# Shared expert of a mixture layer: second products by quarters, all four batches ahead of the routed loop

## The diff under test

The second product of the shared expert is no longer taken by token tiles over four quarters, but by quarters over four token tiles: `shared_out(b, j)` adds quarter j of all four tiles into one PSUM tensor (two tiles in each of its two banks), as soon as that quarter's low part is there. Batches alternate between `cps` and `aps`; all first products but batch 0's go to `bps`. In TensorE's order each quarter of second products is followed by one first product of the next batch. Scaling and adding take two tiles per instruction, 512 columns instead of 256. All four batches stand ahead of the routed loop, and the exponentials and probabilities of router batches 2 and 3 behind it. Ahead of the loop TensorE waits for the last scaling of batch 3.

```diff
--- before.py
+++ after.py
@@ -1178,12 +1178,14 @@
         f_sct, f_sum, f_out = sem("f_sct"), sem("f_sum"), sem("f_out")
         f_rt = [sem(f"f_rt{k}") for k in range(B)]
 
-        EARLY = 3
         SIZED_AFTER = 16
 
         def shared_bank(b, j):
 
-            return (aps, bps, bps, dps)[b][:, j % 2, :]
+            return (bps if b else aps)[:, j % 2, :]
+
+        def shared_sums(b):
+            return cps if b % 2 == 0 else aps
 
         UN = 4
         LEAD = range(-4, 4)
@@ -1447,13 +1449,20 @@
                     last = pe.matmul(shared_bank(b, j), t1[:, 0, kt, j * P:(j + 1) * P], v[:, b, kt, :], start=(g == 0), stop=(g == 3))
                 last.then_inc(g_f, 1)
 
-            def shared_out(b, t):
-                i = b * QT + t
-                pe.wait_ge(g_l, (b + 1) * FT)
-                if i > 1:
-                    pe.wait_ge(g_sc, i - 1)
-                for g, (j, v) in enumerate((j, v) for j in range(FT) for v in (uh, ul)):
-                    last = pe.matmul(aps[:, i % 2, 0:D], v[:, j, t * P:(t + 1) * P], t2[:, 0, j, :], start=(g == 0), stop=(g == 2 * FT - 1))
+            def shared_out(b, j):
+
+                pe.wait_ge(g_l, b * FT + j + 1)
+                if j == 0:
+                    if b == 0:
+                        pe.wait_ge(r_ev, 2 * NHALF + 1)
+                    if b == 1:
+                        pe.wait_ge(g_s, FT)
+                    if b > 1:
+                        pe.wait_ge(g_sc, 2 * (b - 1))
+                for t in range(QT):
+                    for v in (uh, ul):
+                        last = pe.matmul(shared_sums(b)[:, t // 2, t % 2 * D:(t % 2 + 1) * D], v[:, j, t * P:(t + 1) * P], t2[:, 0, j, :],
+                                         start=(j == 0 and t % 2 == 0 and v is uh), stop=(j == FT - 1 and v is ul), skip_group_check=True)
                 last.then_inc(g_y, 1)
 
             for t in range(NT):
@@ -1480,15 +1489,13 @@
             shared_in(0, 2)
             weights(17)
             shared_in(0, 3)
-            for b in range(EARLY):
-                if b + 1 < EARLY:
-                    shared_in(b + 1, 0)
-                    shared_in(b + 1, 1)
-                for t in range(QT):
-                    shared_out(b, t)
-                if b + 1 < EARLY:
-                    shared_in(b + 1, 2)
-                    shared_in(b + 1, 3)
+            shared_in(1, 0)
+            for b in range(B):
+                for j in range(FT):
+                    shared_out(b, j)
+                    n = (b + 1) * FT + j + 1
+                    if n < B * FT:
+                        shared_in(n // FT, n % FT)
 
             def step(i, block_expert):
                 n = i(2)
@@ -1531,16 +1538,9 @@
                     last.then_inc(f_y, 1)
 
             pe.wait_ge(r_ev, 2 * NHALF + 1)
-            pe.wait_ge(g_s, EARLY * FT)
-            pe.wait_ge(g_sc, EARLY * QT)
+            pe.wait_ge(g_s, B * FT)
+            pe.wait_ge(g_sc, 2 * B)
             schedule(pe, step, True)
-            pe.wait_ge(f_z, NB)
-            pe.wait_ge(f_yb, NB)
-            for b in range(EARLY, B):
-                for j in range(FT):
-                    shared_in(b, j)
-                for t in range(QT):
-                    shared_out(b, t)
 
         @block.scalar
         def _(act):
@@ -1597,7 +1597,7 @@
                 act.activation(uf[:, i % 2], shared_bank(b, j), ACT.Silu, scale=size[:, j:j + 1]).then_inc(g_s, 1)
                 act.wait_ge(g_s, i + 1)
                 if b:
-                    act.wait_ge(g_y, b * QT)
+                    act.wait_ge(g_y, i - FT + 1)
                 act.activation(uh[:, j, :], uf[:, i % 2], ACT.Copy).then_inc(g_h, 1)
 
             for k in range(3):
@@ -1624,9 +1624,7 @@
             shared_act(0, 2)
             turned(17)
             shared_act(0, 3)
-            router_exp(2)
-            router_exp(3)
-            for b in range(1, EARLY):
+            for b in range(1, B):
                 for j in range(FT):
                     shared_act(b, j)
 
@@ -1650,9 +1648,8 @@
                     after(act, f_gt, i(-1))
                     act.activation(gf[:, k], zf[:, k], ACT.Silu).then_inc(f_silu, 1)
             schedule(act, step)
-            for b in range(EARLY, B):
-                for j in range(FT):
-                    shared_act(b, j)
+            router_exp(2)
+            router_exp(3)
 
         @block.vector
         def _(dve):
@@ -1753,16 +1750,19 @@
                 dve.wait_ge(g_h, i + 1)
                 dve.tensor_tensor(ul[:, j, :], uf[:, i % 2], uh[:, j, :].bitcast(F32), ALU.subtract).then_inc(g_l, 1)
 
-            def shared_add(b, t):
-                i = b * QT + t
-                dve.wait_ge(g_y, i + 1)
+            def shared_add(b, half):
+                i = 2 * b + half
+                scaled = (ysb, yb_more)[half]
+                tiles = x2[:, 2 * i:2 * i + 2]
+                dve.wait_ge(g_y, (b + 1) * FT)
                 if i == 0:
                     dve.wait_ge(r_s12, 32)
                 if i > 1:
                     dve.wait_ge(g_add, i - 1)
-                dve.tensor_tensor(ysb[:, i % 2], aps[:, i % 2, 0:D], shared_scale[:], ALU.mult).then_inc(g_sc, 1)
+                dve.tensor_tensor(scaled[:], shared_sums(b)[:, half, :].rearrange("p (t d) -> p t d", d=D),
+                                  shared_scale[:].rearrange("p (o d) -> p o d", o=1).to_broadcast([P, 2, D]), ALU.mult).then_inc(g_sc, 1)
                 dve.wait_ge(g_sc, i + 1)
-                dve.tensor_tensor(x2[:, i], x2[:, i], ysb[:, i % 2], ALU.add).then_inc(g_add, 1)
+                dve.tensor_tensor(tiles, tiles, scaled[:], ALU.add).then_inc(g_add, 1)
 
             dve.wait_ge(r_gp, 10)
             sizes(0)
@@ -1816,14 +1816,14 @@
             dve.scalar_tensor_tensor(out=six[:], in0=rest[:], scalar=256.0, in1=two[:, 0:NB - 5], op0=ALU.mult, op1=ALU.add).then_inc(r_slot, 1)
             shared_low(0, 2)
             shared_low(0, 3)
-            chance(2)
-            chance(3)
-            for b in range(EARLY):
-                for t in range(QT):
-                    shared_add(b, t)
-                if b + 1 < EARLY:
-                    for j in range(FT):
+            for b in range(B):
+                if b + 1 < B:
+                    for j in range(FT - 1):
                         shared_low(b + 1, j)
+                shared_add(b, 0)
+                if b + 1 < B:
+                    shared_low(b + 1, FT - 1)
+                shared_add(b, 1)
 
             def step(i, block_expert):
                 n = i(2)
@@ -1856,19 +1856,15 @@
             def routed_add(t):
                 if t % QT == 0:
                     dve.wait_ge(f_rt[t // QT], 16)
-                dve.wait_ge(g_add, t + 1)
+                dve.wait_ge(g_add, t // 2 + 1)
                 dve.scalar_tensor_tensor(out=x2[:, t, :], in0=yrt[:, t], scalar=prob[:, t:t + 1], in1=x2[:, t, :],
                                          op0=ALU.mult, op1=ALU.add).then_inc(f_sum, 1)
 
             dve.wait_ge(r_s12, 48)
             schedule(dve, step, True)
-            for j in range(FT):
-                shared_low(3, j)
-            for t in range(QT):
-                shared_add(3, t)
-                for i in range(EARLY * t, EARLY * (t + 1)):
-                    routed_add(i)
-            for t in range(EARLY * QT, NT):
+            chance(2)
+            chance(3)
+            for t in range(NT):
                 routed_add(t)
 
 
```

## The computation

```python
x = x + attention(layernorm(x), ctx)
h = layernorm(x) * gamma + beta                      # (4, 512, 256)
shared_out = silu(h @ sw1.T) @ sw2.T                 # for every token; sw1 (512, 256), sw2 (256, 512), both quantized
probs = softmax(h @ router_w.T)                      # 8 experts
top_prob, top_idx = max(probs), argmax(probs)
routed_out = silu(h @ ew1[top_idx].T) @ ew2[top_idx].T * top_prob
x = x + shared_out + routed_out
```

## The kernel as it stood

| what | us |
|---|---|
| median of three runs | 641.45 (640.81 to 641.6) |
| the profiled execution | 642.01, its span 640.3 |
| last token scattered to `rows_in`, first block of `hb` asked for | 545.65 |
| first block of `hb` there (first copy of its token numbers) | 547.7 |
| first transpose of the routed loop | 551.09 |
| first product of batch 3, behind the loop | 618.99 |
| last addition of routed rows begins | 637.3 |

### Its profile

One profiled execution on the slowest core, in us unless ns is written; L12 is line 12 of the kernel. 1 busy time (PEld: TensorE's weight loads), 2 busy tenths in 40 slices (PEclk: granted clock), 3 DMA queues, 4 the chain that ended last, 5 costly groups with the idle time before them and its releaser, 6 DMA issues. The chain is left out here.

```text
span 640.3 us, 12373 instructions
## 1 busy us (share of the span) xinstructions
PE 580.2 (91%) x3649; PEld 511.9 (80%) x3650; DVE 522.8 (82%) x1488; ACT 463.6 (72%) x1182; POOL 380.2 (59%) x483
## 2 busy tenths in 40 slices
PE   2779999999999999999999998779989887899983
PEld 2668899999999999999999996667878775688863
DVE  4978998988888988888988889449888876577756
ACT  2659788888888888888888888465666765255550
POOL 5856768856668766677766657165755447044430
PEclk9898999999999999999999999889898969999997
DMA  8863676666866668666666679577658654123317
GB/s 288 230 156 88 180 175 165 148 165 168 210 159 152 164 163 207 161 160 165 165 163 160 153 169 276 165 256 251 214 154 245 88 204 152 59 84 99 98 62 253
DMA packets 59649, 108.44 MB, mean 169 GB/s; under 512 B 10025, under 2 KB 32607, under 8 KB 59327
## 3 DMA queue, kind: packets, MB, share of 16 engines
q1 hardware_dynamic: 57711, 102.53, 59.8%
q0 software_dynamic: 1872, 5.12, 2.3%
HBM read 38.63 MB, written 18.66 MB: 89 GB/s over the span
## 5 line engine op out<-in xcount | busy, mean ns | idle before, releaser
L406 POOL TENSOR_TENSOR sc<-sc,rc 128x128 f32<-128x128 f32 (+3 forms) x256 | 176.3, 720 | 112.6 <-DVE rc L805 112.6
L644 ACT ACTIVATE sc<-sc,nm 128x128 f32<-128x128 f32 (+3 forms) x256 | 140.5, 552 | 0.0
L785 DVE CUSTOM_DVE_ANT_0 sc<-sps,madd 128x512 f32<-128x512 f32 (+3 forms) x256 | 119.5, 486 | 23.4 <-PE sps L522 21.5
L811 DVE TENSOR_TENSOR pl<-tps,ph 128x512 fp32r<-128x512 f32 (+1 forms) x192 | 111.3, 593 | 14.0 <-ACT ph L655 13.7
L522 PE MATMUL sps<-kk,qq 128*128 128x128 f32 (+3 forms) x512 | 106.4, 331 | 2.2 <-DVE mx L785 2.2
L655 ACT ACTIVATE ph<-tps 128x512 fp32r<-128x512 f32 (+1 forms) x192 | 96.4, 520 | 16.1 <-PE tps L537 15.3
L537 PE MATMUL tps<-ident,sc 128*128 128x128 f32 x640 | 94.4, 277 | 7.6 <-DVE pl L811 5.0
L522 PEld LDWEIGHTS sps<-kk,qq 128*128 128x128 f32 x512 | 81.8, 193 | 10.8 <-DVE mx L785 2.8
L537 PEld LDWEIGHTS tps<-ident,sc 128*128 128x128 f32 x640 | 74.4, 142 | 16.1 <-DVE pl L811 6.9
L550 PE MATMUL zps<-ph,vv 128*128 128x512 f32 (+3 forms) x256 | 79.6, 322 | 1.3 <-DVE pl L811 1.3
L550 PE MATMUL zps<-pl,vv 128*128 128x512 f32 (+3 forms) x256 | 73.8, 325 | 0.0
(11 more groups left out here) (194 smaller groups left out, 1388.4 us busy)
## 6 DMA issues: line engine op xcount, KB each, us to landing
kk<-kqt SPq DMA_DIRECT2D x128, 256.0 KB, 4.4
qq<-kqt SPq DMA_DIRECT2D x128, 128.0 KB, 2.4
ww<-in_w SPq DMA_DIRECT2D x18, 512.0 KB, 4.3
zt<-zz SPq DMA_DIRECT2D x32, 256.0 KB, 2.9
zs<-zt SPq DMA_DIRECT2D x8, 1024.0 KB, 6.3
s<-scales SPq DMA_DIRECT2D x1, 3456.0 KB
hb<-rows_in SPq DMA_DIRECT2D x23, 128.5 KB
rows_in<-zero SPq DMA_DIRECT2D x1, 2944.0 KB, 17.0
```

What stands on the lines that cost most here:

```text
L406: pool.tensor_tensor(e, e, rc[:, n % NSB, i:i + 1].to_broadcast([P, S_W[i]]), ALU.mult).then_inc(s_nrm, 1)
L644: last = act.activation(e, e, ACT.Exp, bias=nm[:, n % NSB, i:i + 1], scale=SCALE, accum_out=rs[:, n % NSB, i:i + 1])
L785: last = dve.tensor_tensor_reduce(out=sc[:, n % NSB, S_OFF[i]:S_OFF[i] + S_W[i]], in0=sps[:, where, col:col + S_W[i]], in1=madd[:, b, S_OF ...
L811: dve.tensor_tensor(pl[:, n % 2, o:o + w], tps[:, (n + m) % 2, 0:w], ph[:, n % 2, o:o + w].bitcast(F32), ALU.subtract).then_inc(s_pl[m], 1)
```

## A guess before measuring

It took the shared expert's stage ahead of the loop and the tail as bounds. Start delayed 1.5 us, additions ending near 634.0 instead of 637.8 us: 3.8 us gained, less 0.3 for crowding, giving 637.9 us, range 635.6 to 640.3.

## Timing with the edit

Run time stayed within half a per cent, down by 0.48%.

| | before | changed |
|---|---|---|
| median | 641.67 us (638.76 to 646.3, 20 runs) | 639.85 us (637.33 to 643.33, 20 runs) |
| ratio of the times | | 0.9952, 95% interval 0.9933 to 0.9971 |
| the profiled execution, its span | 642.01, 640.3 | 637.44, 635.4 |
| mean granted clock | 0.962 | 0.964 |

A forecast was written before the change was run, and what follows sets the result against it.

The forecast's parts named there:

- 1.5 us lost ahead of the routed loop: Ahead of the loop: the fourth batch delays its start from 551.1 to 552.3 to 553.3 us, counted as 1.5 us.
- 5.0 us won in the tail behind it: Behind the loop: without batch 3, additions end near 634.0 instead of 637.8 us, despite 1.5 us later requests.
- TensorE's work ahead of the loop, 27.5 us, without gaps: Shared expert's stage: 12 first products of 0.94 us and 16 second ones of 1.01 us, from 522.8 to 550.3 us.
- the 1 us that overlap was allowed to save: Shared expert's stage: successive matmuls overlap, which may take 1 us off TensorE's 27.5 us.
- Two scalings and an addition, 2.1 us, then 0.9 us of issue: Between last second product and loop: 3 x 0.70 us over 512 columns, then 0.92 us of issue; start 552.3 to 553.3 us.
- The exponentials hide behind the loop: Behind the loop: the two exponentials moved there hide under the last scatter; no cost was charged.
- Leaving batch 3 out of the tail is worth more than its place ahead of the loop costs: Whole move: 1.5 us delay ahead of the loop, yet additions end near 634.0 instead of 637.8 us.
- The tail: first rows 3.9 us after their request, 16 additions of 0.40 us, stores there 2.5 us after the last, 0.3 us for crowding: Behind the loop: requests at 623.7 to 625.2 us, rows from 627.6 to 632.2, additions end near 634.0, stores 2.5 us later.
- 0.3 us for crowding: Tail: 0.3 us taken off the 3.8 us gain because stores now lie closer to loads.
- The strongest way to be slower: quarters that don't interlock, a start near 560 us: Ahead of the loop: batches keep 9.2 us between second products, kernel takes 645 us; slower was given 0.09.

The follow-up runs named there:

- the repeat: The changed kernel unaltered, run again on one chip beside quarters with batch 3 behind the loop: 640.89 us, ratio to before 0.9991 (0.9961 to 1.0022).

## Review

### Why the prediction was right, and where its size was off

The prediction was 637.9 us, a gain of 3.5 us: 1.5 us lost ahead of the routed loop, 5.0 us won in the tail behind it. The kernel took 639.85 us, a gain of 1.8 us by the medians and 3.1 us by the ratio (0.9952, 0.9933 to 0.9971). On another chip it was 640.89 us against 641.86 us before, a ratio of 0.9991 (0.9961 to 1.0022), which isn't told from no gain. Direction and range held in the first comparison. The term that was too large is the tail's, and the prediction gave the gain to the wrong half of the change.

**Main cause of the outcome.** Second products by quarters keep TensorE busy ahead of the loop: four batches took 26.5 us there, where three had taken 26.9 us with gaps. That is what makes the kernel faster, and it does so best with batch 3 left behind the loop: 638.81 and 638.51 us on two chips (ratios 0.9935, 0.9900 to 0.9969, and 0.9936, 0.9905 to 0.9968). Moving batch 3 ahead of the loop gives part of it back: on one chip the changed kernel took 2.6 us more by the means, good to 1.5 us. From the writing of the token slots, ahead of which the change touches nothing, to the end, before took 118.6 us, quarters with batch 3 behind 113.8 us in both of its traces, and the changed kernel 115.1 and 117.2 us.

**How the changed kernel's stages add up.** With batch 3 out of the tail, VectorE could add routed rows as soon as they were there (from 625.3 us, 4.2 us after they were asked for, instead of 6.7 us). The time from the last scaling in the loop to the end fell from 21.8 to 18.0 us in one trace and to 20.0 us in another; the loop's start moved from 29.4 to 30.5 and 30.7 us after the slots, because the quarters had made room for the fourth batch. Net, these two stages give 2.7 us in one trace and 0.5 us in the other.

**The two halves apart.** With batch 3 moved ahead and the old order by token tiles, the loop started 9.5 us later than before and the kernel took 647.02 us (ratio 1.0067, 1.0034 to 1.0101). With the quarters and batch 3 left behind the loop, the loop started 3.3 and 2.9 us earlier than before, held by the scatter and the first block's load alone, and the tail was 20.4 us, 1.4 us shorter. Against that kernel, moving batch 3 costs 4.2 to 4.4 us of start and saves 0.4 to 2.4 us of tail. So in either order the move costs more than it saves. The prediction weighed the two together and missed that the first alone was the better half.

**Step by step.**

- *TensorE's work ahead of the loop, 27.5 us, without gaps.* Right: the chain there is TensorE alone. From 521.41 to 547.86 us it took 26.5 us, which is the 27.5 us less the 1 us that overlap was allowed to save. A quarter of second products cost 0.94 us, not the 1.01 us that 4.05 / 4 gave: each of these matmuls is recorded for 0.28 us, the next starts 0.12 us after it, and 4.05 us hold a slower first one and the last one's full length once per 32.
- *Two scalings and an addition, 2.1 us, then 0.9 us of issue.* Measured 547.88 to 550.83 us, 2.95 us. The start came 1.1 and 1.3 us later than before, where 1.5 was forecast.
- *The exponentials hide behind the loop.* Right: their last result was there at 619.2 us, 6 us ahead of the first addition. Put back ahead, they delayed the start by 1.4 us.
- *Leaving batch 3 out of the tail is worth more than its place ahead of the loop costs.* This is the step that failed, although the sum's sign held. It charged the place ahead with 1.5 us against the old order's start; against the start that the quarters alone give it costs 4.2 to 4.4 us, and it saves 0.4 to 2.4 us of tail.
- *The tail: first rows 3.9 us after their request, 16 additions of 0.40 us, stores there 2.5 us after the last, 0.3 us for crowding.* This is the mis-sized term. With the 3.7 us from the last scaling to the first request, the same in both traces, it makes 16.8 us, 5.0 less than the 21.8 of before. Measured were 3.7 + 4.2 + 6.4 + 3.6 = 18.0 us in the first trace (the parts are rounded), 3.7 + 4.0 + 8.4 + 3.9 = 20.0 us in the second: shorter by 3.8 and by 1.8 us. The rows came and the additions ran as forecast in the first; what was missed is that stores issued into 372 GB/s of traffic end 3.6 us after the last addition instead of 2.5, and that in the second the additions had to wait for rows. The 0.3 us for crowding should have been 1.2 to 3.2 us more. Three traces with nothing of the shared expert in the tail and loads that landed within 7.0 us had it at 17.8 to 18.0 us; two had loads that took 8.1 and 9.0 us and tails of 19.2 and 20.0 us. In the second of these VectorE stood 1.85 us for the third load, with stores issued before it had landed. Before, the same loads had the DMA engines for themselves until the first store at 629.85 us, and VectorE, busy with batch 3, was later than they were in any case.
- *The strongest way to be slower: quarters that don't interlock, a start near 560 us.* It didn't come about; the start was at 550.8 us. The order by token tiles shows that its price was real: start at 562.0 us, kernel at 647.02 us.

**What stays open.** The wider scalings and the later exponentials came with the quarters in the runs that show their worth. Neither was tried alone in the kernel before. The traces bound them: put back ahead in the changed kernel, the exponentials cost 1.4 us of start; in the kernel before, TensorE waited 0.66 us for the first scaling, which stood behind them on VectorE; and the wide form saves 0.15 us per scaling. Each is less than the 2.9 to 3.3 us by which the loop starts earlier with batch 3 behind it, and far less than the 8.4 us between the starts with all four batches ahead, by token tiles and by quarters. Why the loads of some executions land 2 us later isn't settled; that early stores compete with them fits the trace, but no run held the stores back. The loop's own length varied from 65.8 to 67.4 us (70.0 in one trace, with a 3.89 us wait for a block) among kernels with the same loop, so of the 0.8 us between before and after nothing is put down to the change. Letting TensorE into the loop ahead of the last scaling brought the first transpose 3.3 us forward but the first product only 1.2 us, since VectorE stood in the same place; its time, 639.02 us, isn't told apart from the changed kernel's, nor from the 638.81 us of quarters with batch 3 behind on the same chip. Whether the moved batch stops costing time once that wait is looser stays open.

### What to carry to other kernels

When a change both tightens a stage and moves work into the room that it makes, price the tightening alone too: here it let the loop start about 3 us earlier, up to the scatter that it must wait for, and the moved batch spent 4.2 to 4.4 us of start on a tail that gave 0.4 to 2.4 us back. A second product that accumulates by the quarters in which its input appears, into PSUM banks that alternate, keeps TensorE busy where a product by output tiles has to wait for the whole input. Once the computing is out of a tail, its transfers set the end: add up loads and stores together (here 4.20 MB at 372 GB/s) before taking the old landing times for granted.

### What the runs showed of the hardware

- With loads and stores back to back one core moved 372 GB/s over 10 us (1.09 on the profile's scale of DMA busy share); with loads alone, from 626 to 628 us of the kernel before, 358 GB/s.
- After 3.0 us without matmuls, two transposes and another 0.9 us of waiting TensorE's first four matmuls of 512 columns took 1.93 us, in the repeat 1.79 us, where 1.22 us were measured after a pause of 1.4 us: the granted clock was 0.76 from 550 to 555 us against 1.00. In the kernel before, 32 matmuls of 256 columns took 5.33 us after a pause of 2.67 us, where the 32 of the batch before them, ahead of which TensorE had paused 0.20 us, took 4.05 us.
- A scaling of 512 columns from PSUM took 0.69 us where two of 256 took 2 x 0.42 us, so the wide form saved 0.15 us each.
